# Graph attention over edges: the logits' sums on ScalarE, and a VectorE step that begins with both sums of z

## The chip, the cores and the metric

One core of a Trainium2 chip runs the whole program. The metric is device time in microseconds (us), the median of three executions.

## The reference, cut to what matters

Four graph networks follow one another over 2048 nodes, 512 features and 32768 edges sorted by destination. The change touches only the second, a graph attention of three rounds. Per round:

```python
xl = x @ Wl[k] + bl[k]
xr = x @ Wr[k] + br[k]
ef = ea2 @ We[k]
m = jax.nn.leaky_relu(xl[src2] + xr[dst2] + ef, SLOPE)
logit = m @ att[k]
alpha = _segment_softmax(logit, dst2, n)
out = jax.ops.segment_sum(xl[src2] * alpha[:, None], dst2, num_segments=n) + b_out[k]
```

## The kernel before, in words

`stage_attention_edges` runs once per round, so three times. Edges lie in 288 chunks of 128, one edge per partition, and two chunks with destinations in one tile of 128 nodes form a pair. A round has 144 pairs (`NP`). Each engine runs its own software pipeline over steps u: in its step it works on pairs of different age (the lags `L_S` = 1 to `L_ACC` = 6), in the order in which the code stands. Steps are unrolled by 8 (`UP`) inside a hardware loop, so an engine comes to a loop boundary every 8 steps, 18 times a round, and there `Tiles.of` (line 844) loads the tile numbers of the next 8 pairs into registers of that engine's sequencer. Waits on semaphores are written before each operation.

For a pair with halves e = 0 and 1:
- GpSimd gathers the rows xl[src] (512 wide, and in column `D` the linear part of the logit) into `c.G`.
- TensorE makes z = xr[dst] + ef in PSUM by three matmuls per half (lines 1073 to 1075); half e may begin when VectorE has read the half e of the pair before (`s_s`).
- VectorE's step: add(e) (line 1145) gives `S` = z + G; dot(e) (line 1149) gives the sum of max(S, 0) * att in `c.dot`. Two small operations turn the dots into logits: `lga` = 0.8 * dot + G[:, D] (line 1179) and `lg` = lga + lin (line 1190).
- ScalarE writes `masked`, the logit where the edge goes to the node of the column and about -1e30 elsewhere (lines 1121 and 1126); TensorE turns it (line 1062).
- VectorE takes `cmax` (the maximum over the turned 128x256, line 1157), `mnew` (1163), `diff` (1169), and keeps the new maximum in `MA` (1174).
- ScalarE makes `scale` and `PT` by exp (1111, 1113) with `rowsum`; TensorE turns PT (1082); ScalarE copies it to `Wt` (1105); TensorE multiplies it with G into PSUM (1091).
- VectorE rescales and adds: `ACC` = ACC * scale + PSUM (1185) and `den` = den * scale + rowsum (1193).

Of the kernel before, what the change touches and what calls it, by code (L numbers as in the profile page):

```python
# [9 lines left out]
ALU = mybir.AluOpType  # L10
ACT = mybir.ActivationFunctionType
# [3 lines left out]
N, D, E = 2048, 512, 32768  # L15
# [11 lines left out]
SLOPE = 0.2  # L27
# [5 lines left out]
UP = 8  # L33
NP = 144
PW = 5
HR = 3
PAIRS_AT = {0: 0, 2: 160 + 2, 3: 320 + 3, 6: 480 + 6}
# [10 lines left out]
def wait(eng, sem, value):  # L48

    if isinstance(value, int) and value <= 0:  # L50
        return
    eng.wait_ge(sem, value)
# [10 lines left out]
def back(k, u, lag, unroll=U):  # L63

    return k * unroll + (u - lag), (u - lag) % unroll, k + (u - lag) // unroll

def live(i, count):

    return not isinstance(i, int) or 0 <= i < count  # L70

def run_steps(eng, count, step, lag=0, unroll=U):

    peeled = max(1, -(-lag // unroll))
    for k in range(peeled):
        for u in range(unroll):
            step(k, u)
    with eng.Fori(peeled, count // unroll) as k:  # L80
        for u in range(unroll):
            step(k, u)
    for u in range(lag):
        step(count // unroll, u)

def tile_of(buf, t):

    return buf[:, t * D:(t + 1) * D] if isinstance(t, int) else buf[:, bass.ds(t * D, D)]

def col(buf, i, n=1):
    return buf[:, i * n:(i + 1) * n] if isinstance(i, int) else buf[:, bass.ds(i * n, n)]
# [872 lines left out]
def stage_attention_edges(nc, c, name, table, att, we):  # L966
# [10 lines left out]
    L_S, L_MSK, L_MT, L_EXP, L_AGG, L_ACC = 1, 2, 3, 4, 5, 6  # L977
# [4 lines left out]
    with nc.Block() as block:  # L982
        @block.sync
        def _(sp):
            sp.dma_start(c.attB[:, :], att.partition_broadcast(P)).then_inc(s_in, 16)
            for a in range(2):
                sp.dma_start(WeB[:, a, :], we[a, :].partition_broadcast(P)).then_inc(s_in, 16)
            for n in range(3):
                sp.dma_start(We32[2 * n:2 * n + 2, :], we).then_inc(s_in, 16)
# [32 lines left out]
    with nc.Block() as block:  # L1022
# [74 lines left out]
        @block.scalar  # L1097
        def _(act):
            def step(k, u):
                q, v, _ = back(k, u, L_AGG, UP)  # L1100
                b = v % 2
                if live(q, NP):
                    wait(act, s_pT, q + 1)
                    wait(act, s_agg, q - 1)
                    nc.scalar.activation(c.Wt[:, b, :], c.ps[:, B_W + b, 0:2 * P], ACT.Copy).then_inc(s_w, 1)  # L1105
                q, v, _ = back(k, u, L_EXP, UP)
                b = v % 2
                if live(q, NP):
                    wait(act, s_df, q + 1)
                    wait(act, s_den, q - 3)  # L1110
                    nc.scalar.activation(c.scale[:, v % 4:v % 4 + 1], c.diff[:, 2 * b:2 * b + 1], ACT.Exp)
                    wait(act, s_pT, q - 1)
                    nc.scalar.activation(c.PT[:, b, :], c.ps[:, B_M + b, 0:2 * P], ACT.Exp,
                                         bias=c.diff[:, 2 * b + 1:2 * b + 2],
                                         accum_out=c.rowsum[:, v % 4:v % 4 + 1]).then_inc(s_exp, 1)
                q, v, _ = back(k, u, L_MSK, UP)
                b = v % 2
                if live(q, NP):
                    wait(act, s_mT, q - 1)
                    for e in range(2):  # L1120
                        nc.scalar.activation(c.masked[:, b, e, :], c.iota[:, :], ACT.Abs,
                                             bias=col(c.nloc, q * 2 + e)).then_inc(s_abs, 1)
                    wait(act, s_lg, q + 1)
                    for e in range(2):
                        wait(act, s_abs, 2 * q + e + 1)
                        last = nc.scalar.activation(c.masked[:, b, e, :], c.masked[:, b, e, :], ACT.Identity, scale=-FAR,
                                                    bias=c.lg[:, 2 * b + e:2 * b + e + 1])
                    last.then_inc(s_msk, 1)
            run_steps(act, NP, step, lag=L_AGG, unroll=UP)

        @block.vector
        def _(dve):
            def step(k, u):
                j, v, r = back(k, u, L_S, UP)
                m, w, _ = back(k, u, L_MT, UP)
                q, x, _ = back(k, u, L_ACC, UP)
                tm, tq = of_max.of(k, u), of_sum.of(k, u)
                jv, mv, qv = live(j, NP), live(m, NP), live(q, NP)
                vb, mb, qb = v % 2, w % 2, x % 2

                def add(e):
                    wait(dve, s_z, 2 * j + e + 1)
                    wait(dve, s_dot, 2 * j + e - 1)
                    wait(dve, s_got[2 * v + e], 16 * (r + 1))
                    nc.vector.tensor_tensor(c.S[:, e, :], c.ps[:, B_Z + e, :], c.G[:, 2 * v + e, 0:D], ALU.add).then_inc(s_s, 1)  # L1145

                def dot(e):
                    wait(dve, s_s, 2 * j + e + 1)
                    nc.vector.scalar_tensor_tensor(c.S[:, e, :], c.S[:, e, :], 0.0, c.attB[:, :], ALU.max, ALU.mult,  # L1149
                                                   accum_out=c.dot[:, 2 * vb + e:2 * vb + e + 1]).then_inc(s_dot, 1)  # L1150
                if jv:
                    add(0)
                if mv:
                    cmax, mnew = c.cmax[:, mb:mb + 1], c.mnew[:, mb:mb + 1]
                    MA = c.MA[:, bass.ds(tm * 2, 2)]
                    wait(dve, s_mT, m + 1)
                    nc.vector.tensor_reduce(cmax, c.ps[:, B_M + mb, 0:2 * P], AX.X, ALU.max).then_inc(s_mx, 1)
                if jv:
                    add(1)
                if mv:  # L1160
                    wait(dve, s_mx, m + 1)
                    wait(dve, s_upd, m)
                    nc.vector.scalar_tensor_tensor(mnew, cmax, MA[:, 1:2], MA[:, 0:1], ALU.add, ALU.max).then_inc(s_mn, 1)
                if jv:
                    dot(0)
                if mv:
                    wait(dve, s_mn, m + 1)
                    wait(dve, s_exp, m - 1)
                    nc.vector.tensor_scalar(c.diff[:, 2 * mb:2 * mb + 2], MA, mnew, None, ALU.subtract).then_inc(s_df, 1)
                if jv:  # L1170
                    dot(1)
                if mv:
                    wait(dve, s_df, m + 1)
                    nc.vector.tensor_scalar(MA[:, 0:1], mnew, 0.0, None, ALU.add).then_inc(s_upd, 1)
                if jv:
                    G2 = c.G[:, 2 * v:2 * v + 2, D]
                    wait(dve, s_dot, 2 * j + 2)
                    wait(dve, s_lg, j)
                    nc.vector.scalar_tensor_tensor(c.lga[:, :], c.dot[:, 2 * vb:2 * vb + 2], 1.0 - SLOPE, G2,
                                                   ALU.mult, ALU.add).then_inc(s_lga, 1)  # L1180
                if qv:
                    den, acc = c.den[:, bass.ds(tq, 1)], tile_of(c.ACC, tq)
                    wait(dve, s_agg, q + 1)
                    wait(dve, s_acc, q)
                    nc.vector.scalar_tensor_tensor(acc, acc, c.scale[:, x % 4:x % 4 + 1], c.ps[:, B_O + qb, :],  # L1185
                                                   ALU.mult, ALU.add).then_inc(s_acc, 1)
                if jv:
                    wait(dve, s_lga, j + 1)
                    wait(dve, s_msk, j - 1)
                    nc.vector.tensor_tensor(c.lg[:, 2 * vb:2 * vb + 2], c.lga[:, :], col(c.lin, j, 2), ALU.add).then_inc(s_lg, 1)  # L1190
                if qv:
                    wait(dve, s_den, q)
                    nc.vector.scalar_tensor_tensor(den, den, c.scale[:, x % 4:x % 4 + 1], c.rowsum[:, x % 4:x % 4 + 1],
                                                   ALU.mult, ALU.add).then_inc(s_den, 1)
            of_max = Tiles(nc, dve, c.tiles_p, PAIRS_AT[L_MT], NP, L_MT, UP)
            of_sum = Tiles(nc, dve, c.tiles_p, PAIRS_AT[L_ACC], NP, L_ACC, UP)
            run_steps(dve, NP, step, lag=L_ACC, unroll=UP)

# [944 lines left out]
```

## Time and profile before

| | before |
|---|---|
| median of 3 executions | 6447.21 us (6446.82 to 6448.31) |
| the profiled execution, its own time | 6454.08 us |
| its span, first to last instruction | 6452.2 us |
| mean granted TensorE clock | 0.953 of full |
| busy: TensorE, VectorE, ScalarE, GpSimd | 79%, 72%, 38%, 51% of the span |

The profile is of one execution; times in it are us from the span's start, durations of one instruction often ns. A row of the timeline gives start, duration, engine, line, operation and out<-in; in square brackets stands how long the engine had been idle before it, and what released it ("issue": nothing that the profile shows). PE is TensorE, PEld its weight loads, DVE is VectorE, ACT ScalarE, POOL GpSimd; a name with q behind it is an engine's sequencer. Consecutive instructions of one engine overlap by their tails, so a step is best read from start to start.

### The profile page before, as it was taken

How to read it: one execution, taken by the hardware profiler on the slowest of the kernel's cores; microseconds unless marked ns; L12 is line 12 of the kernel's file. 1: busy time of each engine (PE TensorE's matmuls, PEld its weight loads, DVE VectorE, ACT ScalarE, POOL GpSimd, SP SyncE). 2: the span in 40 equal slices, each digit the busy share in tenths (PEclk: the TensorE clock that was granted, in tenths of full speed). 3: DMA queues.
4: the chain of work that ended last, by engine and by line, in shares of the span. 5: the costliest groups of instructions: out<-in, count | busy, mean ns of one | idle time of the engine just before them, and what ended most of it. 6: DMA issues, size and time to landing. Idle time of an engine off the chain costs nothing. (4 is left out here: it accounts for less than half of the span.)

```text
span 6452.2 us, 92323 instructions
## 1 busy us (share of the span) xinstructions
PE 5105.2 (79%) x17000; PEld 2839.5 (44%) x17001; DVE 4656.0 (72%) x11881; ACT 2427.3 (38%) x5285; POOL 3295.3 (51%) x3264
## 2 busy tenths in 40 slices
PE   0008988678888778887788866888866999999989
PEld 0007822234444344443344431232233777777754
DVE  5014477369999889998898987747732788888865
ACT  0004300124444234443344441010011888888854
POOL 4777477184443744445644425737702655555500
PEclk9999999789999999999999988999987999999999
DMA  4023277215554155552355536747723666666610
GB/s 135 28 93 136 97 222 208 82 60 149 144 146 131 50 143 145 141 147 70 104 146 145 143 108 177 208 132 209 208 71 105 147 131 131 131 131 130 131 62 25
DMA packets 334629, 823.38 MB, mean 128 GB/s; under 512 B 61426, under 2 KB 79218, under 8 KB 334276
## 3 DMA queue, kind: packets, MB, share of 16 engines
q0 software_dynamic: 211712, 596.42, 36.3%
q1 hardware_dynamic: 122820, 225.90, 10.7%
q8 instruction: 33, 0.54, 0.0%
q14 instruction: 64, 0.52, 0.0%
HBM read 722.36 MB, written 99.73 MB: 127 GB/s over the span
## 5 line engine op out<-in xcount | busy, mean ns | idle before, releaser
L1048 POOL DMA_INDIRECT G<-table_att,idx x864 | 823.2, 953 | 1106.6 <-PE ps L1091 950.3
L1091 PE MATMUL ps<-G,Wt 128*128 128x512 f32 x1728 | 853.6, 619 | 2.0 <-DVE ACC L1185 2.0
L878 PE MATMUL ps<-G,hot 128*128 128x512 f32 x1088 | 591.8, 633 | 207.3 <-DMA G<-table,idx 189.6
L815 POOL DMA_INDIRECT G<-table,idx x544 | 514.6, 946 | 372.3 <-ACT idx L803 206.5
L1145 DVE TENSOR_TENSOR S<-ps,G 128x512 f32<-128x512 f32 x864 | 589.7, 683 | 107.6 <-issue 89.4
L1073 PE MATMUL ps<-XRh,oT 128*128 x864 | 435.1, 504 | 291.9 <-DVE S L1145 217.0
L1149 DVE SCALAR_TENSOR_TENSOR S<-S,attB 128x512 f32<-128x512 f32 x864 | 598.1, 693 | 0.0
L1105 ACT ACTIVATE Wt<-ps 128x256 f32<-128x256 f32 x432 | 165.5, 383 | 1059.7 <-PE ps L1082 1059.5
L895 DVE TENSOR_TENSOR ACC<-ACC,ps 128x512 f32 x544 | 374.3, 688 | 197.7 <-PE ps L878 190.4
L1591 POOL DMA_INDIRECT X<-table_xr,idxr x272 | 431.7, 1587 | 96.4 <-issue 79.6
L1583 POOL DMA_INDIRECT X<-table,idxl x272 | 271.9, 1000 | 369.9 <-PE ps L1604 304.7
L1614 PE MATMUL ps<-W2h,hTh 128*128 128x512 f32 x1088 | 450.5, 414 | 0.0
L878 PEld LDWEIGHTS ps<-G,hot 128*128 128x128 f32 x1088 | 164.5, 189 | 634.6 <-DVE ACC L895 363.6
L1616 PE MATMUL ps<-W2h,hTl 128*128 128x512 f32 x1088 | 427.4, 393 | 0.0
L1615 PE MATMUL ps<-W2l,hTh 128*128 128x512 f32 x1088 | 426.9, 392 | 0.0
L1091 PEld LDWEIGHTS ps<-G,Wt 128*128 128x128 f32 x1728 | 313.9, 203 | 230.5 <-issue 230.1
L803 ACT ACTIVATE idx<-rec 128x4 int32 (+1 forms) x204 | 42.0, 207 | 989.8 <-DMA G<-table,idx 643.2
L378 PE MATMUL ps<-ident,ea 128*128 128x128 f32 x272 | 69.2, 431 | 420.2 <-DVE ea L465 408.7
L1073 PEld LDWEIGHTS ps<-XRh,oT 128*128 128x128 f32 x864 | 164.7, 191 | 531.6 <-issue 366.1
L1075 PE MATMUL ps<-WeR,eT 128*128 128x512 f32 x864 | 355.2, 411 | 0.0
L1074 PE MATMUL ps<-XRl,oT 128*128 x864 | 351.3, 407 | 0.0
L1271 PE MATMUL ps<-W,xT 128*128 128x512 f32 x768 | 347.3, 607 | 2.0 <-DVE out L1345 2.0
(314 smaller groups left out, 12332.0 us busy)
## 6 DMA issues: line engine op xcount, KB each, us to landing
oT<-hots_turned SPq DMA_DIRECT2D x216, 256.0 KB
hots_turned<-hTs SPq DMA_DIRECT2D x72, 256.0 KB
attrs_turned<-eTs SPq DMA_DIRECT2D x68, 256.0 KB, 2.0
eT<-attrs_turned SPq DMA_DIRECT2D x136, 128.0 KB, 3.0
G<-table_att,idx POOLq DMA_INDIRECT x864, 3.4
table_att<-out SPq DMA_DIRECT2D x48, 260.0 KB, 2.0
by_dst<-pads SPq DMA_DIRECT2D x17, 560.0 KB, 7.1
wide<-by_dst SPq DMA_DIRECT2D x1, 9520.0 KB
```

The costliest lines, as they stand in the source:

```text
L815: pool.indirect_dma_start(out=c.G[:, u, 0:width], out_offset=None, in_=table, in_offset=bass.IndirectOffsetOnAxis(ap=c.idx[:, u:u + 1], ax ...
L878: nc.tensor.matmul(c.ps[:, u, :], c.hot[:, u, :], c.G[:, u, 0:D], start=True, stop=True).then_inc(s.used, 1)
L895: nc.vector.tensor_tensor(acc, acc, c.ps[:, slot, :], ALU.add).then_inc(s_add, 1)
L1048: pool.indirect_dma_start(out=c.G[:, v, 0:TW], out_offset=None, in_=table, in_offset=bass.IndirectOffsetOnAxis(ap=c.idx16[:, v:v + 1], axis=0)
L1073: nc.tensor.matmul(z, o, tile_of(c.XRh, t), start=True, stop=False)
L1091: last = nc.tensor.matmul(c.ps[:, B_O + b, :], c.Wt[:, b, e * P:(e + 1) * P], c.G[:, 2 * v + e, 0:D], start=(e == 0), stop=(e == 1))
L1145: nc.vector.tensor_tensor(c.S[:, e, :], c.ps[:, B_Z + e, :], c.G[:, 2 * v + e, 0:D], ALU.add).then_inc(s_s, 1)
L1149: nc.vector.scalar_tensor_tensor(c.S[:, e, :], c.S[:, e, :], 0.0, c.attB[:, :], ALU.max, ALU.mult, accum_out=c.dot[:, 2 * vb + e:2 * vb + ...
L1591: pool.indirect_dma_start(out=c.SG[:, v, :], out_offset=None, in_=table_xr, in_offset=bass.IndirectOffsetOnAxis(ap=c.idxr[:, v:v + 1], axi ...
L1614: nc.tensor.matmul(o, h, c.W2h[:, b * D:(b + 1) * D], start=(b == 0), stop=False)
L1615: nc.tensor.matmul(o, h, c.W2l[:, b * D:(b + 1) * D], start=False, stop=False)
L1616: last = nc.tensor.matmul(o, c.hTl[:, v % 2, b * P:(b + 1) * P], c.W2h[:, b * D:(b + 1) * D], start=False, stop=(b == KD - 1))
```

## The change

Three things are edited. The logits' two small sums (`lga`, `lg`) move from VectorE to ScalarE, as two operations of one column each. The rescaling of `den` moves to ScalarE too, at the end of its step, so ScalarE also loads tile numbers. And VectorE's step is ordered anew: add(0), add(1), cmax, mnew, dot(0), diff, dot(1), MA, ACC.

```diff
@@ ScalarE
                     wait(act, s_df, q + 1)
                     wait(act, s_den, q - 3)
+                    wait(act, s_acc, q - 3)
...
-                    wait(act, s_lg, q + 1)
+                    wait(act, s_dot, 2 * q + 2)
+                    wait(act, s_lg, 2 * q)
+                    for e in range(2):
+                        nc.scalar.activation(c.lga[:, e:e + 1], c.dot[:, 2 * b + e:2 * b + e + 1], ACT.Identity,
+                                             scale=1.0 - SLOPE, bias=c.G[:, 2 * v + e, D:D + 1]).then_inc(s_lga, 1)
+                    for e in range(2):
+                        wait(act, s_lga, 2 * q + e + 1)
+                        nc.scalar.activation(c.lg[:, 2 * b + e:2 * b + e + 1], c.lga[:, e:e + 1], ACT.Identity,
+                                             bias=col(c.lin, q * 2 + e)).then_inc(s_lg, 1)
                     for e in range(2):
                         wait(act, s_abs, 2 * q + e + 1)
+                        wait(act, s_lg, 2 * q + e + 1)
...
-            run_steps(act, NP, step, lag=L_AGG, unroll=UP)
+                q, v, _ = back(k, u, L_ACC, UP)
+                t = of_den.of(k, u)
+                if live(q, NP):
+                    den = c.den[:, bass.ds(t, 1)]
+                    wait(act, s_exp, q + 1)
+                    wait(act, s_den, q)
+                    nc.scalar.activation(den, den, ACT.Identity, scale=c.scale[:, v % 4:v % 4 + 1],
+                                         bias=c.rowsum[:, v % 4:v % 4 + 1]).then_inc(s_den, 1)
+            of_den = Tiles(nc, act, c.tiles_p, PAIRS_AT[L_ACC], NP, L_ACC, UP)
+            run_steps(act, NP, step, lag=L_ACC, unroll=UP)
@@ VectorE
                 def dot(e):
                     wait(dve, s_s, 2 * j + e + 1)
+                    wait(dve, s_lga, 2 * (j - 2) + e + 1)
...
                 if jv:
                     add(0)
+                    add(1)
                 if mv:
...
                     nc.vector.tensor_reduce(cmax, c.ps[:, B_M + mb, 0:2 * P], AX.X, ALU.max).then_inc(s_mx, 1)
-                if jv:
-                    add(1)
-                if mv:
                     wait(dve, s_mx, m + 1)
...
-                if jv:
-                    G2 = c.G[:, 2 * v:2 * v + 2, D]
-                    wait(dve, s_dot, 2 * j + 2)
-                    wait(dve, s_lg, j)
-                    nc.vector.scalar_tensor_tensor(c.lga[:, :], c.dot[:, 2 * vb:2 * vb + 2], 1.0 - SLOPE, G2,
-                                                   ALU.mult, ALU.add).then_inc(s_lga, 1)
...
-                if jv:
-                    wait(dve, s_lga, j + 1)
-                    wait(dve, s_msk, j - 1)
-                    nc.vector.tensor_tensor(c.lg[:, 2 * vb:2 * vb + 2], c.lga[:, :], col(c.lin, j, 2), ALU.add).then_inc(s_lg, 1)
-                if qv:
-                    wait(dve, s_den, q)
-                    nc.vector.scalar_tensor_tensor(den, den, c.scale[:, x % 4:x % 4 + 1], c.rowsum[:, x % 4:x % 4 + 1],
-                                                   ALU.mult, ALU.add).then_inc(s_den, 1)
```

```order
L1145 TENSOR_TENSOR S<-ps,G 128x512
L1157 TENSOR_REDUCE cmax<-ps 128x1
L52 REGISTER_ALU
L1145 TENSOR_TENSOR S<-ps,G 128x512
L1163 ISA
L1163 SCALAR_TENSOR_TENSOR mnew<-cmax,MA 128x1
```

Here an add stands between cmax and mnew. The same step of the kernel before goes on, past the two dots, with

```order
L1174 TENSOR_SCALAR MA<-mnew 128x1
L1179 SCALAR_TENSOR_TENSOR lga<-dot,G 128x2
L1185 ISA
L1185 SCALAR_TENSOR_TENSOR ACC<-ACC,scale,ps 128x512
L52 REGISTER_ALU
L1190 ISA
L1190 TENSOR_TENSOR lg<-lga,lin 128x2
L1193 ISA
L1193 SCALAR_TENSOR_TENSOR den<-den,scale,rowsum 128x1
```

Three of these five operations, lga, lg and den, are the ones that the change takes off this engine.

VectorE at the same place of the changed kernel, the whole step (line numbers are those of the changed kernel):

```order
L1164 TENSOR_TENSOR S<-ps,G 128x512
L52 REGISTER_ALU
L1164 TENSOR_TENSOR S<-ps,G 128x512
L1178 TENSOR_REDUCE cmax<-ps 128x1
L1181 ISA
L1181 SCALAR_TENSOR_TENSOR mnew<-cmax,MA 128x1
L1169 SCALAR_TENSOR_TENSOR S,dot<-S,attB 128x512
L1187 TENSOR_SCALAR diff<-MA,mnew 128x2
L1169 SCALAR_TENSOR_TENSOR S,dot<-S,attB 128x512
L1192 TENSOR_SCALAR MA<-mnew 128x1
L1197 ISA
L1197 SCALAR_TENSOR_TENSOR ACC<-ACC,scale,ps 128x512
```

The second add has moved ahead of cmax, mnew stands directly behind cmax whose result it needs, and lga, lg and den are gone, with the waits that the sequencer held for lg and den.

ScalarE, one step of the kernel before:

```order
L1105 ACTIVATE Wt<-ps 128x256
L1111 ACTIVATE scale<-diff 128x1
L1113 ACTIVATE PT,rowsum<-ps,diff 128x256
L1121 ACTIVATE masked<-iota,nloc 128x128 x2
L1126 ACTIVATE masked<-masked,lg 128x128 x2
```

The second part of masked follows directly on the first, and needs lg from VectorE.

ScalarE, the first step behind a loop boundary of the changed kernel, where it loads tile numbers too:

```order
L1105 ACTIVATE Wt<-ps 128x256
L1112 ACTIVATE scale<-diff 128x1
L1114 ACTIVATE PT,rowsum<-ps,diff 128x256
L1122 ACTIVATE masked<-iota,nloc 128x128 x2
L1127 ACTIVATE lga<-dot,G 128x1 x2
L1131 ACTIVATE lg<-lga,lin 128x1 x2
L1136 ACTIVATE masked<-masked,lg 128x128 x2
L844 TENSOR_LOAD tiles_p
L1145 ISA
L1145 ACTIVATE den<-den,rowsum,scale 128x1
```

Four operations of one column stand between the two parts of masked, and one behind them.

## Rows read from the trace of the kernel before

**Rows 1.** Windows: busy us (instructions) per engine, granted clock, over 16 loop iterations.

```profile
1464.00:2053.00 589.00, 526.88 (x1792) 289.94 (x1792) 538.54 (x1792) 267.50 (x1024) 248.89 (x289) 0.97 0.53 146
```

**Rows 2.** Timeline of VectorE, one step inside an iteration (dot(0), mnew, diff, MA left out).

```profile
1703.03 0.68 DVE L1145 TENSOR_TENSOR S<-ps,G 128x512 f32<-128x512 f32 x1
...
1703.65 0.42 DVE L1157 TENSOR_REDUCE cmax<-ps 128x1 f32<-128x256 f32 x1
...
1703.99 0.68 DVE L1145 TENSOR_TENSOR S<-ps,G 128x512 f32<-128x512 f32 x1
...
1705.46 0.70 DVE L1149 SCALAR_TENSOR_TENSOR S<-S,attB 128x512 f32<-128x512 f32 x1
...
1706.20 0.16 DVE L1179 SCALAR_TENSOR_TENSOR lga<-dot,G 128x2 f32<-128x2 f32 x1
...
1706.40 0.75 DVE L1185 SCALAR_TENSOR_TENSOR ACC<-ACC,scale,ps 128x512 f32 x1
...
1707.07 0.15 DVE L1190 TENSOR_TENSOR lg<-lga,lin 128x2 f32<-128x2 f32 x1
1707.14 0.21 DVE L1193 SCALAR_TENSOR_TENSOR den<-den,scale,rowsum 128x1 f32 x1
1707.27 0.68 DVE L1145 TENSOR_TENSOR S<-ps,G 128x512 f32<-128x512 f32 x1
```

**Rows 3.** Timeline of TensorE, the same step.

```profile
1703.86 0.49 PE L1073 MATMUL ps<-XRh,oT 128*128 x1 [0.25 <-DVE S L1145]
...
1704.72 0.50 PE L1073 MATMUL ps<-XRh,oT 128*128 x1
...
1705.74 1.88 PE L1091 MATMUL ps<-G,Wt 128*128 128x512 f32 x4
...
1707.46 0.38 PE L1062 MATMUL ps<-ident,masked 128*128 128x128 f32 x2
...
1708.09 0.49 PE L1073 MATMUL ps<-XRh,oT 128*128 x1 [0.25 <-DVE S L1145]
```

**Rows 4.** Timeline of ScalarE, the same step.

```profile
1705.94 0.38 ACT L1105 ACTIVATE Wt<-ps 128x256 f32<-128x256 f32 x1 [2.14 <-PE ps L1082]
1706.22 0.19 ACT L1111 ACTIVATE scale<-diff 128x1 f32<-128x1 f32 x1
...
1707.35 0.69 ACT L1126 ACTIVATE masked<-masked,lg 128x128 f32<-128x128 f32 x2
```

**Rows 5.** Timeline of VectorE and TensorE around a loop boundary.

```profile
1719.12 0.75 DVE L1185 SCALAR_TENSOR_TENSOR ACC<-ACC,scale,ps 128x512 f32 x1
...
1721.69 0.69 DVE L1145 TENSOR_TENSOR S<-ps,G 128x512 f32<-128x512 f32 x1 [1.62 <-issue]
...
1722.52 0.49 PE L1073 MATMUL ps<-XRh,oT 128*128 x1 [1.96 <-DVE S L1145]
...
1728.17 0.42 DVE L1157 TENSOR_REDUCE cmax<-ps 128x1 f32<-128x256 f32 x1 [1.50 <-PE ps L1062]
```

**Rows 6.** Tile-number loads there: durations min/median/max ns, first and last start.

```profile
L844 DVEq TENSOR_LOAD <-tiles_p x2: 594/595/596, 1720.0 to 1720.8; - x2
```

**Rows 7.** Windows, as rows 1, of the stretch after that boundary.

```profile
1723.90:1727.50 3.60, 3.60 (x8) 1.85 (x8) 2.63 (x11) 2.09 (x8) 0.00 (x0) 0.54 0.25 75
```

**Rows 8.** VectorE's idle time ahead of line 1145, whole trace: us, times.

```profile
  issue: 89.4, 54
```

**Rows 9.** VectorE's idle time ahead of line 1157, whole trace: us, times.

```profile
  PE ps L1062: 62.5, 46
```

**Rows 10.** Timeline: TensorE behind the first boundary of rounds one and two.

```profile
1464.94 0.49 PE L1073 MATMUL ps<-XRh,oT 128*128 x1 [1.54 <-DVE S L1145]
...
2318.08 0.49 PE L1073 MATMUL ps<-XRh,oT 128*128 x1 [1.57 <-DVE S L1145]
```

**Rows 11.** Timeline of VectorE in a later stage: an operation that needs the one before.

```profile
4286.76 0.75 DVE L2034 SCALAR_TENSOR_TENSOR S<-ps,dis,row 128x512 f32<-128x512 f32 x1 [2.74 <-PE ps L633]
4287.66 0.49 DVE L2035 TENSOR_SCALAR ACC<-S,dis 128x512 f32 x1 [0.15 <-DVE S L2034]
```

More of the change, by code:

```diff
@@ L1174, in step @@
                     nc.vector.tensor_scalar(MA[:, 0:1], mnew, 0.0, None, ALU.add).then_inc(s_upd, 1)
-                if jv:
-                    G2 = c.G[:, 2 * v:2 * v + 2, D]
-                    wait(dve, s_dot, 2 * j + 2)
-                    wait(dve, s_lg, j)
-                    nc.vector.scalar_tensor_tensor(c.lga[:, :], c.dot[:, 2 * vb:2 * vb + 2], 1.0 - SLOPE, G2,
-                                                   ALU.mult, ALU.add).then_inc(s_lga, 1)
                 if qv:
-                    den, acc = c.den[:, bass.ds(tq, 1)], tile_of(c.ACC, tq)
+                    acc = tile_of(c.ACC, tq)
                     wait(dve, s_agg, q + 1)
```

## The prediction

> **What bounds the kernel now.** I read the busy table by windows first, then the timelines of one step, then the waits. Over 16 loop iterations of a round, 128 steps in 589.0 us, VectorE is busy 538.5 us and TensorE 526.9 us, 91% and 89%; ScalarE has 267.5 us of work [rows 1]. So a step costs 4.60 us on average and two engines are nearly full. The timelines say how they are tied.
>
> Inside an iteration VectorE's step lasts 1707.27 - 1703.03 = 4.24 us, start to start, with no idle time in brackets: it runs back to back [rows 2]. TensorE does its step of 1708.09 - 1703.86 = 4.23 us with 0.25 us of idle time ahead of z0, in which it waits for add(0) [rows 3]. There is a second tie. z1 starts at 1704.72, 0.73 us behind add(1), which stands behind cmax; then come the turned PT, the aggregation at 1705.74 and the turned masked from 1707.46 to 1707.84, for which the next cmax waits. From cmax at 1703.65 round this loop to 1707.84 are 4.19 us, and the next cmax, 0.62 us behind the add(0) of 1707.27, comes at 1707.89 [rows 2, 3]. So VectorE's own work and the loop cmax, add(1), z1, aggregation, masked, cmax are equal to within 0.05 us: work taken off VectorE alone would gain nothing, and the order of add(1) matters as much as the three small operations.
>
> The rest of the 4.60 us is at the loop boundary. There VectorE stops for 1.62 us with no releaser (54 times, 89.4 us in all) [rows 5, 8], while its sequencer makes two tile-number loads of 0.59 us each [rows 6]. TensorE then idles 1.96 us; from 1723.9 to 1727.5 its granted clock is 0.54, that is nearly all at 1.2 GHz instead of 2.4; it comes late with masked, and cmax waits 1.50 us [rows 5, 7]. Such waits of cmax sum to 62.5 us, 46 times, six of them of some 0.75 us at the starts of rounds; so 40 lasting 58 us belong to boundaries [rows 9].
>
> **The change, part by part.** There are 3 x 144 = 432 pairs and 54 boundaries.
>
> Removed from VectorE's step: the slot of lga, 1706.40 - 1706.20 = 0.20 us; of lg, 0.07; of den, 1707.27 - 1707.14 = 0.13 [rows 2]. Together 0.40 us.
>
> Moved: add(1) ahead of cmax. Its own slot stays, but it no longer covers the result of cmax, which mnew needs. Today the slot of cmax is 1703.99 - 1703.65 = 0.34 us and its duration 0.42 [rows 2]. A dependent operation with an address in a register and a wait that the sequencer holds, as mnew has, is seen in a later stage: it starts 4287.66 - 4286.76 = 0.90 us behind one of 0.75 us, so 0.15 us behind its end [rows 11]. The slot of cmax becomes 0.42 + 0.15 = 0.57 us, 0.23 more. From below, a next operation starts 0.04 us behind the end of the last (lga ends 1706.36, ACC starts 1706.40 [rows 2]): 0.46, 0.12 more. I take 0.23, since the row of 0.15 has the same kind of wait, and 0.02 for the dot behind mnew, whose two waits the sequencer then has to catch up with (0 to 0.10). VectorE's step: 4.24 - 0.40 + 0.25 = 4.09 us, bounds 3.96 to 4.17.
>
> Can the others follow? TensorE's own step is at most 4.23 - 0.25 = 3.98 us [rows 3]. And the loop of before is cut: z1 now waits only for an add(1) that starts 0.6 us behind add(0), and can follow z0 at once, 0.86 us behind it. From add(0): z0 at 0.83, z1 at 1.69 at the latest, aggregation at 2.71, masked done at 4.81; cmax is due at 4.09 + 1.22 = 5.31. That leaves 0.50 us of slack where there was 0.05. So the whole 0.15 us of VectorE counts: 432 x 0.15 = 65 us (bounds 30 to 121).
>
> Added on ScalarE: five operations of one column per step. ScalarE's step is now from Wt at 1705.94 to the end of masked at 1708.04, 2.10 us, and it idles 2.14 [rows 4]. An operation of one column takes 0.19 us (scale) [rows 4], one of 128 columns 0.69 for two, overlapping [rows 4]; so each of the five lies between 0.1 and 0.4 us, and with two dependent hand-overs of at most 0.15 I add 1.1 us, at most 2.3. The step becomes 3.2 us of 4.09. Queued behind them are masked, then the next Wt. masked is wanted by TensorE one step later (the ones ending 1708.04 are turned at about 1711.7, one step after those of 1707.46 [rows 3, 4]), so 1.1 us more fits into 3.6. The dots it waits for are there: dot(1) starts at 1705.46 and lasts 0.70 [rows 2], the first lga would stand at 1707.35. Its tile-number load of 0.59 us falls once in 8 steps into the remaining 0.9 us. Cost: nothing, as long as ScalarE's step stays under 4.09. The new waits (dot for the lga of two pairs before, scale for ACC of some pairs before) are for work whole steps old. GpSimd's gathers are released by the aggregation as before.
>
> The price of these five, by the Trainium skill, "ScalarE: Activation LUTs", "What ACT_TABLE_LOAD costs": 186 ns and 0.833 ns per column, and 93 ns more for each pointer operand, thus about 0.28 us for lga and lg and 0.37 for den; that would make 1.5 us in a row, still hidden.
>
> At the boundary: the loads start 0.88 us behind ACC (1719.12 to 1720.0), the next add(0) 1.69 us behind the first load [rows 5, 6]. Between ACC and the loads the sequencer has lg and den with their held waits, and it reaches ACC late since lga waits for the dot's sum just ahead (ACC starts 0.04 us behind the end of lga although it does not need it [rows 2]). Without them ACC can be handed over while dot(1) runs, and the loads begin up to 0.7 us earlier. The stop then shrinks from 1.70 us over a normal slot to 1.1; bounds 1.6 (only the work for lg and den gone) and 0.95. Gain 54 x 0.6 = 32 us (5 to 40).
>
> The clock: TensorE's idle time at a boundary shrinks with the stop, from 1.96 to some 1.3 us. In this trace 40 boundaries with 1.9 us and more were followed by the late cmax, and at two with 1.54 and 1.57 us none was [rows 10]: they were the first of rounds one and two. So some of the 40 vanish; I take 24 to stay. Each costs less: today 1.50 us with 0.05 of slack, so TensorE is 1.55 late; with 0.50 of slack 1.05. 58 - 24 x 1.05 = 33 us gained; from 58 (all gone) to 16 (all 40 stay).
>
> Sum: 65 + 32 + 33 = 130 us. 6454.1 - 130 = 6324 for a profiled execution; the profiled one lies 6.9 us above the median of the runs, so the median goes to **6317 us**, 2% faster. A measurement of this kernel tells about 0.2%, 13 us, from no change.
>
> **The rivals.**
> - *The sequencer gains nothing at the boundary and every slow clock stays.* For it: the loads themselves are untouched, and two boundaries are thin evidence. Then 65 + 5 + 16 = 86 us: 6361; with the dependent pair at its upper price (30 instead of 65) 6396.
> - *The dependent pair costs nothing.* Then 0.40 us of each step is gained: 432 x 0.40 = 173, with 32 and 33 gives 6209. The Trainium skill says so in "VectorE: DVE Perf Modes", "The DRAIN you can't avoid": the semaphore between two operations "costs nothing extra here". Against it stands 0.15 us of idle time between the two [rows 11]. With the lower price of 0.12 and all slow clocks gone it is 121 + 32 + 58 = 211: 6236.
> - *ScalarE becomes the bound: slower.* If each of the five costs its full duration and a hand-over, 0.39 + 0.15, the step is 2.10 + 2.7 = 4.8 us, and masked and Wt pace everything. It decides from 4.60 us a step, the average of today, that is from 0.50 us for each of the five. Price: 8 steps and a load of 0.59 are 39.0 us instead of 36.8, over 54 iterations 119 us more: 6566. For it: the skill's rule in "ScalarE: Activation LUTs", "Rules for kernel authors", to do adds and multiplies on VectorE and not on ScalarE. Against it: 0.19 us for scale, and 2.14 us idle per step [rows 4].
> - *No change.* TensorE's loop holds after all, because the slack of 0.50 us is not there: then only the boundary moves, within some 10 us: 6440.
>
> **How the numbers follow.** Forecast (6270 to 6360) 0.60; faster than that 0.14; the small gain, 6360 to 6434, 0.16; no change 0.04; slower 0.06. Faster 0.90, same 0.04, slower 0.06. The range takes the forecast and the near halves of its two neighbours: 6236, the sum of the lower price with all slow clocks gone, to 6390.
>
> **What would show each step.** Inside an iteration add(0) to add(0) at 4.09 us, cmax to mnew at 0.57, no idle time of cmax; z1 directly behind z0. ScalarE's idle time ahead of Wt near 0.9 us, still released by the turned PT. VectorE's idle time at the boundary near 1.1 us instead of 1.62, fewer than 40 waits of cmax for masked, near 1.0 each, and a mean granted clock above 0.953. The prediction is wrong if VectorE waits for ScalarE anywhere (mnew late, ACC late), if the aggregation waits for Wt, or if the hand-over cmax to mnew takes over 0.4 us, which eats the gain of the step.

## The result and the profile after

The changed kernel takes **6262.75 us** (median of four runs, 6259.88 to 6264.64); the kernel before, run beside it, 6447.01 (6444.42 to 6448.31). The ratio is 0.9714, 95% interval 0.9697 to 0.9731: 184 us less, where 130 were forecast. The time lies inside the stated range of 6236 to 6390 us. The profiled span is 6260.1 us instead of 6452.2, and the mean granted clock 0.964 instead of 0.953.

Three words stand for the same things throughout: a *slot* is the time from the start of an operation to the start of the next one on its engine, the *stop* is VectorE's idle time at a loop boundary, and a *late cmax* is a cmax that waits for the turned masked.

First the window that answers to [rows 1], 128 steps (16 loop iterations). Behind the length stand the busy times of TensorE, its weight loads, VectorE, ScalarE and GpSimd, then the granted clock, the DMA engines' busy share and GB/s:

```profile
1458.00:1992.00 534.00, 486.83 (x1794) 289.32 (x1793) 491.03 (x1408) 409.12 (x1666) 257.83 (x288) 1.00 0.56 160
```

A step costs 534.0 / 128 = 4.17 us on average instead of 4.60. ScalarE's work rose from 267.5 to 409.1 us in the same number of steps, 1.11 us a step, which is the 1.1 that the five added operations were given. The granted clock is 1.00 throughout.

VectorE's timeline, one step inside an iteration, as [rows 2]:

```profile
1700.61 1.28 DVE L1164 TENSOR_TENSOR S<-ps,G 128x512 f32<-128x512 f32 x2
1701.81 0.41 DVE L1178 TENSOR_REDUCE cmax<-ps 128x1 f32<-128x256 f32 x1
1702.41 0.22 DVE L1181 SCALAR_TENSOR_TENSOR mnew<-cmax,MA 128x1 f32<-128x1 f32 x1 [0.20 <-DVE cmax L1178]
...
1703.29 0.69 DVE L1169 SCALAR_TENSOR_TENSOR S<-S,attB 128x512 f32<-128x512 f32 x1
1703.90 0.15 DVE L1192 TENSOR_SCALAR MA<-mnew 128x1 f32 x1
1703.97 0.74 DVE L1197 SCALAR_TENSOR_TENSOR ACC<-ACC,scale,ps 128x512 f32 x1
1704.62 1.28 DVE L1164 TENSOR_TENSOR S<-ps,G 128x512 f32<-128x512 f32 x2
1705.82 0.41 DVE L1178 TENSOR_REDUCE cmax<-ps 128x1 f32<-128x256 f32 x1
```

The step is 1704.62 - 1700.61 = 4.01 us (forecast 4.09, before 4.24). The one idle time in it is the new one: mnew stands 0.20 us, waiting for the cmax directly ahead. The slot of cmax is now 1702.41 - 1701.81 = 0.60 us (0.57 forecast, 0.34 before).

TensorE's timeline of the same step, as [rows 3]:

```profile
1701.43 0.49 PE L1073 MATMUL ps<-XRh,oT 128*128 x1 [0.23 <-DVE S L1164]
...
1702.23 0.40 PE L1073 MATMUL ps<-XRh,oT 128*128 x1
...
1703.14 1.88 PE L1091 MATMUL ps<-G,Wt 128*128 128x512 f32 x4
...
1704.86 0.38 PE L1062 MATMUL ps<-ident,masked 128*128 128x128 f32 x2
...
1705.45 0.49 PE L1073 MATMUL ps<-XRh,oT 128*128 x1 [0.21 <-DVE S L1164]
```

z1 now follows z0 directly, 0.80 us behind it. The turned masked is done at 1705.24, and cmax wants it at 1705.82: 0.58 us of slack where there was 0.05 (0.50 forecast).

ScalarE's timeline of the same step, as [rows 4]:

```profile
1700.71 0.47 ACT L1127 ACTIVATE lga<-dot,G 128x1 f32<-128x1 f32 x2
1701.11 0.48 ACT L1131 ACTIVATE lg<-lga,lin 128x1 f32<-128x1 f32 x2
...
1702.11 0.37 ACT L1145 ACTIVATE den<-den,rowsum,scale  x1
1703.34 0.38 ACT L1105 ACTIVATE Wt<-ps 128x256 f32<-128x256 f32 x1 [0.86 <-PE ps L1082]
```

Still 0.86 us idle ahead of Wt, released by the turned PT (about 0.9 forecast). den takes 0.37 us with its two operands of one column; by the Trainium skill, "ScalarE: Activation LUTs", "What ACT_TABLE_LOAD costs", 186 ns and 93 more for each pointer make 0.37, and the row agrees.

VectorE and TensorE around a loop boundary, as [rows 5]:

```profile
1690.66 0.74 DVE L1197 SCALAR_TENSOR_TENSOR ACC<-ACC,scale,ps 128x512 f32 x1
1692.44 0.69 DVE L1164 TENSOR_TENSOR S<-ps,G 128x512 f32<-128x512 f32 x1 [1.04 <-issue]
...
1693.28 0.49 PE L1073 MATMUL ps<-XRh,oT 128*128 x1 [1.35 <-DVE S L1164]
```

The loads there, as [rows 6]:

```profile
L844 DVEq TENSOR_LOAD <-tiles_p x2: 594/602/610, 1690.8 to 1691.5; - x2
```

They begin 0.14 us behind the start of ACC instead of 0.88. The idle time of each of VectorE's lines over the whole trace, as [rows 8, 9] (the last columns: busy us and mean ns, then idle us ahead of the line and what ended most of it):

```profile
L1164 DVE TENSOR_TENSOR S<-ps,G 128x512 f32<-128x512 f32 x864 | 554.4, 682 | 77.7 <-issue 57.5 <-DMA G<-table_att,idx 20.1
...
L1178 DVE TENSOR_REDUCE cmax<-ps 128x1 f32<-128x256 f32 x432 | 178.4, 413 | 3.2 <-PE ps L1062 3.1
...
L1181 DVE SCALAR_TENSOR_TENSOR mnew<-cmax,MA 128x1 f32<-128x1 f32 x432 | 94.9, 220 | 88.9 <-DVE cmax L1178 88.9
```

No line of VectorE's step waits for ScalarE. The stops fell from 89.4 to 57.5 us in all, the late cmax from 62.5 to 3.1. With 0.22 or 0.23 us less in each of 432 steps (95 to 99 us), 32 at the stop and 59 of late cmax, 186 to 190 of the 192 us between the spans are placed.

### The profile page after: what moved, and what is told of

It reads as the page before. It is cut to its first block and busy times, and to the rows that moved or that the text cites. A ratio compares the mean times of both kernels' runs of the same rounds, so it can differ in the third digit from the quotient of the medians.

```text
span 6260.1 us, 94328 instructions
## 1 busy us (share of the span) xinstructions
PE 4966.8 (79%) x17000; PEld 2833.5 (45%) x17001; DVE 4506.0 (72%) x10585; ACT 2904.0 (46%) x7446; POOL 3328.2 (53%) x3264
## 5 line engine op out<-in xcount | busy, mean ns | idle before, releaser
L1048 POOL DMA_INDIRECT G<-table_att,idx x864 | 850.3, 984 | 894.8 <-PE ps L1091 738.1
L1091 PE MATMUL ps<-G,Wt 128*128 128x512 f32 x1728 | 814.4, 594 | 0.9 <-DVE ACC L1197 0.9
L878 PE MATMUL ps<-G,hot 128*128 128x512 f32 x1088 | 592.8, 635 | 206.1 <-DMA G<-table,idx 190.9
L1164 DVE TENSOR_TENSOR S<-ps,G 128x512 f32<-128x512 f32 x864 | 554.4, 682 | 77.7 <-issue 57.5
L1073 PE MATMUL ps<-XRh,oT 128*128 x864 | 386.7, 448 | 238.0 <-DVE S L1164 163.3
L1091 PEld LDWEIGHTS ps<-G,Wt 128*128 128x128 f32 x1728 | 294.8, 190 | 210.1 <-issue 210.1
L937 PE MATMUL ps<-G,hot 128*128 128x512 f32 x544 | 295.0, 634 | 66.9 <-DMA G<-in_x_dram,idx 57.9
```

Of the source, the lines that this page charges most:

```text
L878: nc.tensor.matmul(c.ps[:, u, :], c.hot[:, u, :], c.G[:, u, 0:D], start=True, stop=True).then_inc(s.used, 1)
L1048: pool.indirect_dma_start(out=c.G[:, v, 0:TW], out_offset=None, in_=table, in_offset=bass.IndirectOffsetOnAxis(ap=c.idx16[:, v:v + 1], axis=0)
L1073: nc.tensor.matmul(z, o, tile_of(c.XRh, t), start=True, stop=False)
L1091: last = nc.tensor.matmul(c.ps[:, B_O + b, :], c.Wt[:, b, e * P:(e + 1) * P], c.G[:, 2 * v + e, 0:D], start=(e == 0), stop=(e == 1))
```

## The experiments

Each was timed in three rounds beside the kernel before, whose median in the three groups of runs was 6444.52, 6442.75 and 6445.71 us. Ratios are to it, with a 95% interval; differences to the changed kernel are to its 6262.75 us, so they carry the few us by which these groups differ.

**The order alone, on the kernel before.**

```diff
                 if jv:
                     add(0)
+                    add(1)
                 if mv:
                     ... cmax ...
-                if jv:
-                    add(1)
```

> The kernel before with only the new order: add(1) directly behind add(0), mnew directly behind cmax; lga, lg and den stay on VectorE. If VectorE's own work sets the step once the loop through add(1) is cut, the step grows by the hand-over cmax to mnew, from 4.24 to 4.49 us, the stop at a boundary stays at 1.65 us and the late cmax falls from 1.5 to about 0.6 us: about 6510 us, slower than before. Rival, that the order is what gains (the loop through add(1) was the bound): step 4.24 or less and shorter waits of cmax, 6420 us or less.

Measured: 6521.06 us, ratio 1.0116 (1.0099 to 1.0133), slower by 77 us. Its VectorE:

```profile
1698.98 1.28 DVE L1145 TENSOR_TENSOR S<-ps,G 128x512 f32<-128x512 f32 x2
...
1700.79 0.22 DVE L1162 SCALAR_TENSOR_TENSOR mnew<-cmax,MA 128x1 f32<-128x1 f32 x1 [0.20 <-DVE cmax L1158]
...
1703.46 1.28 DVE L1145 TENSOR_TENSOR S<-ps,G 128x512 f32<-128x512 f32 x2
...
1707.99 1.28 DVE L1145 TENSOR_TENSOR S<-ps,G 128x512 f32<-128x512 f32 x2
```

The first of these steps is 4.48 us, the second 4.53, and 4.53 is the usual one: the median over the middle iterations of the three rounds, where the kernel before has 4.25. So a step is 0.28 to 0.29 us longer; the forecast had 0.25 for this part (0.23 and 0.02). That is 121 to 125 us. Of these 49 come back, since the late cmax fell to 13.4 us, and 72 to 76 remain, where 77 were measured.

**The moved operations alone, in the old order.** On the changed kernel, add(1) goes back behind cmax.

```diff
                 if jv:
                     add(0)
-                    add(1)
                 if mv:
                     ... cmax ...
+                if jv:
+                    add(1)
```

> The changed kernel with the old order on VectorE: add(0), cmax, add(1), mnew, dots; lga, lg and den on ScalarE. If the loop cmax, add(1), z1, aggregation, masked, cmax holds, the step inside an iteration stays at 4.2 us with VectorE waiting about 0.4 us for masked in each step; that idle time then swallows part of the stop at the boundary, and the slow clock there goes: about 6317 us. Rival, VectorE's work alone counts: step 3.8 us, 6165 us. Rival, nothing is gained without the order: 6430 us or more.

Measured: 6316.26 us, 0.9798 (0.9781 to 0.9814), 54 us above the changed kernel. Its line of cmax, columns as in the lines of VectorE above:

```profile
L1177 DVE TENSOR_REDUCE cmax<-ps 128x1 f32<-128x256 f32 x432 | 182.8, 423 | 145.3 <-PE ps L1062 145.3
```

and the start of z1 in one of its steps, 0.73 us behind the start of add(1):

```profile
1704.74 0.50 PE L1073 MATMUL ps<-XRh,oT 128*128 x1 [0.39 <-DVE S L1164]
```

cmax now waits for masked in 366 of 432 steps, 0.40 us each, and TensorE waits for add(1): this is the loop cmax, add(1), z1, aggregation, masked, and it holds the step at 4.22 us although VectorE is relieved of three operations. What these gain without the order lies at the boundary: the stops fell from 89.4 to 57.1 us, no long wait of cmax follows them, and cmax does not wait in the first step of an iteration. The operations alone gain 128 us, the order alone loses 77, together they gain 182 (all three against this group's 6444.52). The order is worth having only once the operations are off.

**One more operation at the boundary.** On the changed kernel, VectorE adds two constants, 512 columns, ahead of the first add of an iteration; nobody uses the result.

```diff
+                if u == 0 and jv:
+                    nc.vector.tensor_tensor(c.pad[:, :], c.attB[:, :], c.attB[:, :], ALU.add)
                 if jv:
                     add(0)
```

> The changed kernel with one more VectorE operation of 512 columns (about 0.61 us) ahead of add(0) in the first step of each iteration; its result is used by nobody. TensorE's idle time at the boundary is then back near 1.9 us. If the length of that idle time decides over the slow clock, the late cmax comes back at some 40 of 54 boundaries with about 1.0 us each: 33 + 40 = 73 us more than the changed kernel, 6336 us. Rival, the slow clock went for another reason (the shorter step, TensorE fuller): only the 33 us, 6296 us, cmax not waiting.

Measured: 6286.49 us, 0.9753 (0.9737 to 0.9770), 24 us above the changed kernel. At a boundary, VectorE and TensorE:

```profile
1694.88 0.69 DVE L1172 TENSOR_TENSOR pad<-attB 128x512 f32<-128x512 f32 x1 [0.76 <-issue]
...
1696.31 0.49 PE L1073 MATMUL ps<-XRh,oT 128*128 x1 [1.66 <-DVE S L1164]
```

TensorE's idle time is 1.66 us here and up to 1.8 in the third round, not the 1.9 that the run was to reach: about 0.3 us of the operation's slot of 0.61 lies in the loads' shadow, and VectorE's idle time ahead of it is 0.76 us instead of 1.04. cmax waits 6.9 us in all, 7 times. The granted clock is 1.00 from 1694 to 1702 us; three boundaries of the third round, at 1.8 us, are followed by the lower clock.

**Two operations there.** The same edit with two of them.

> As the run with the longer stop, but with two VectorE operations of 512 columns ahead of the first add(0) of an iteration. One of them left TensorE idle for 1.66 us at the boundary, with the granted clock at 1.00 behind it; two make it about 2.25 us. If the length of that idle time decides, the slow clock and the late cmax come back at most of the 54 boundaries: 2 x 0.5 x 54 = 55 us for the operations and 40 to 54 us for cmax, 6260 + 100 = 6360 us. Rival, that the new step keeps the clock up whatever the stop: 6315 us and cmax not waiting.

Measured: 6328.09 us, 0.9821 (0.9804 to 0.9837). Two boundaries of its trace, TensorE and the next cmax:

```profile
1700.89 0.49 PE L1073 MATMUL ps<-XRh,oT 128*128 x1 [2.26 <-DVE S L1164]
...
1706.42 0.43 DVE L1181 TENSOR_REDUCE cmax<-ps 128x1 f32<-128x256 f32 x1 [0.96 <-PE ps L1062]
...
1771.50 0.49 PE L1073 MATMUL ps<-XRh,oT 128*128 x1 [2.26 <-DVE S L1164]
```

and the windows behind them, columns as in [rows 1]:

```profile
1701.00:1705.00 4.00, 4.00 (x11) 2.51 (x12) 3.72 (x12) 1.91 (x9) 0.62 (x1) 0.67 0.44 133
1770.00:1774.00 4.00, 2.50 (x10) 1.79 (x11) 3.72 (x10) 1.31 (x6) 1.92 (x2) 1.00 0.52 146
```

The same idle time of 2.26 us is followed by a clock of 0.67 once and of 1.00 another time. Over the whole trace cmax waits for masked only 18 times, 20.1 us, though all 54 boundaries have the longer stop. The 6328 us lie between the 6360 expected and the 6315 of the rival. The length of TensorE's idle time is therefore not all that decides.

**One operation there, on the kernel before.** The first of these two edits, made on the old kernel.

> The kernel before with one more VectorE operation of 512 columns ahead of add(0) at each boundary, so that TensorE idles about 2.4 us there instead of 1.96. If the length of that idle time alone decided over the slow clock, all 54 boundaries would have the late cmax instead of 40: 25 to 33 us for the operation and 20 us for cmax, 6443 + 50 = 6493 us. Rival, what decides is also where in time the idle falls: the late cmax does not grow in number, or shrinks, and the time is 6475 us or less.

Measured: 6477.35 us, 1.0052 (1.0036 to 1.0069), 32 us above. At one boundary:

```profile
1721.29 0.49 PE L1073 MATMUL ps<-XRh,oT 128*128 x1 [2.29 <-DVE S L1145]
...
1726.89 0.42 DVE L1159 TENSOR_REDUCE cmax<-ps 128x1 f32<-128x256 f32 x1 [1.46 <-PE ps L1062]
```

The late cmax rose from 46 times and 62.5 us to 54 times and 73.7. The lower clock followed about 48 of 54 boundaries at 2.3 us, where it followed 42 at 2.0 to 2.1; in the new kernel about 14 at 2.3. But the added operation also shifts every boundary in time, and the kernel before, without it, has boundaries with the same idle time and no lower clock. This is one, TensorE and the window behind it:

```profile
1612.60 0.49 PE L1073 MATMUL ps<-XRh,oT 128*128 x1 [1.96 <-DVE S L1145]
...
1614.00:1617.50 3.50, 3.17 (x13) 1.70 (x11) 3.36 (x13) 2.09 (x8) 0.35 (x1) 1.00 0.30 80
```

The idle time is the 1.96 us of [rows 5], the work behind it is the same, and the clock is 1.00 where [rows 7] have 0.54. There are seven such boundaries, with 1.95 us or more.

**The loads later, on the kernel before.** Both tile-number loads are written behind cmax and add(1), where VectorE has queued work that covers part of them.

```diff
-                tm, tq = of_max.of(k, u), of_sum.of(k, u)
                 ...
                 if jv:
                     add(1)
+                tm, tq = of_max.of(k, u), of_sum.of(k, u)
                 if mv:
+                    MA = c.MA[:, bass.ds(tm * 2, 2)]
```

> The kernel before with one edit: VectorE's two tile-number loads issued behind cmax and add(1), ahead of mnew, instead of at the start of the step. If the stop (89 us) and the late cmax behind the slow clock (58 us) both hang on these loads, they go, and some 20 to 30 us come back as a late mnew: 6445 - 120 = 6325 us, with steps of 4.24 us otherwise. Rival, that the slow clock has another cause: cmax keeps waiting at most boundaries and only 60 to 90 us are gained, 6370 us.

Measured: 6346.37 us, 0.9852 (0.9836 to 0.9869), 96 us faster than the kernel before, by the place of two loads of 0.59 us. Its lines of VectorE:

```profile
L1144 DVE TENSOR_TENSOR S<-ps,G 128x512 f32<-128x512 f32 x864 | 589.5, 683 | 27.6 <-DMA G<-table_att,idx 18.5 <-issue 9.0
...
L1155 DVE TENSOR_REDUCE cmax<-ps 128x1 f32<-128x256 f32 x432 | 181.5, 420 | 3.4 <-PE ps L1062 3.2
...
L1163 DVE SCALAR_TENSOR_TENSOR mnew<-cmax,MA 128x1 f32<-128x1 f32 x432 | 91.4, 212 | 38.6 <-issue 37.4 <-DVE cmax L1155 1.2
```

There are 80 us less of stops, 37 paid ahead of mnew, and 59 less of late cmax, 102 us together where 96 were measured. The granted clock from 1440 to 2000 us is 1.00, where it is 0.96 in the kernel before.

**The loads later, on the changed kernel**, behind cmax:

> The changed kernel with VectorE's two tile-number loads issued behind cmax instead of at the start of the step. The sequencer has handed over both adds and cmax by then and would be held for cmax's result anyway. If the stop of 1.06 us at a boundary is these loads standing in nobody's shadow, it falls to 0.4 us or less: 35 to 57 us less than the changed kernel, about 6217 us. Rival, the sequencer is itself held at the adds' waits and the loads come no earlier than cmax's end: then mnew is late by up to 1.2 us in those steps and the time stays at 6260 us or above.

Measured: 6226.84 us, 0.9663 (0.9647 to 0.9679), 36 us below the changed kernel. No stop is left ahead of the adds; mnew's wait rose from 88.9 to 116.0 us.

**A dot between the dependent pair.** On the changed kernel the order becomes add(0), add(1), cmax, dot(0), mnew, dot(1), diff, ACC, MA.

```diff
                     ... cmax ...
+                if jv:
+                    dot(0)
                 if mv:
                     ... mnew ...
                 if jv:
-                    dot(0)
+                    dot(1)
                 ... diff, ACC, MA ...
```

> The changed kernel with dot(0) between cmax and mnew, dot(1) between mnew and diff, and MA behind ACC, so that no operation of VectorE stands directly behind the one whose result it needs. If the 0.20 us of idle time ahead of mnew (88.9 us in all) is only the hand-over, the step falls from 4.02 to about 3.77 us (TensorE's own is near 3.65): 432 x 0.25 = 108 us less than the changed kernel, 6155 us. Rival: diff now comes 0.5 us later, ScalarE's scale and PT wait for it, and TensorE or ScalarE becomes the bound: 6220 us or more.

Measured: 6155.70 us, 0.9554 (0.9538 to 0.9570), 107 us below the changed kernel. Its step:

```profile
1700.77 0.74 DVE L1195 SCALAR_TENSOR_TENSOR ACC<-ACC,scale,ps 128x512 f32 x1
...
1702.68 0.41 DVE L1177 TENSOR_REDUCE cmax<-ps 128x1 f32<-128x256 f32 x1
1703.02 0.68 DVE L1169 SCALAR_TENSOR_TENSOR S<-S,attB 128x512 f32<-128x512 f32 x1
1703.62 0.21 DVE L1184 SCALAR_TENSOR_TENSOR mnew<-cmax,MA 128x1 f32<-128x1 f32 x1
...
1704.50 0.74 DVE L1195 SCALAR_TENSOR_TENSOR ACC<-ACC,scale,ps 128x512 f32 x1
```

From ACC to ACC are 3.73 us, 0.28 less than 4.01, so 121 us. The slot of cmax is 1703.02 - 1702.68 = 0.34 us again instead of 0.60, which is 0.26 of the 0.28: all but 0.02 us is the pair taken apart, though MA moved too. mnew, with the same address in a register and the same held wait, now starts with no delay. 21 us go back at the boundary, where the stops rose from 57.5 to 78.5 in all.

**Both together**: the dot between, and both loads behind cmax.

> The two edits together: dot(0) between cmax and mnew, and the two tile-number loads behind cmax. If both gains hold, the stop is gone too, but the loads can delay dot(0) by some 0.5 us, since the sequencer no longer has a hold in which to hide them: about 6125 us. Rival: the loads cost as much behind cmax as at the start of the step, no better than with dot(0) between alone, 6155 us.

Measured: 6129.13 us, 0.9514 (0.9499 to 0.9530). The stop now stands ahead of dot(0): 45.2 us, 54 times.

**The loads apart.** From there, the load for mnew goes behind dot(0), that for ACC behind dot(1).

```diff
-                tm, tq = of_max.of(k, u), of_sum.of(k, u)
                 if jv:
                     dot(0)
+                tm = of_max.of(k, u)
                 ...
                 if jv:
                     dot(1)
+                tq = of_sum.of(k, u)
```

> The run with dot(0) between and late loads, with the two loads taken apart: the tile numbers for mnew are loaded behind dot(0), those for ACC behind dot(1). In that run the loads held up dot(0) by 0.85 us at each of 54 boundaries (45.2 us in all). Behind the dots each load of 0.6 us has an operation of 0.6 us in front of it that runs meanwhile, so most of it goes: about 6090 us. Rival, TensorE is the bound by then (its step is near 3.65 us), and only part shows: 6115 us or above.

Measured: **6095.21 us**, 0.9456 (0.9441 to 0.9472), the fastest of all: 168 us below the changed kernel and 350 below the one before. Windows, columns as in [rows 1], of a stretch of its first round:

```profile
1458.00:1934.00 476.00, 471.69 (x1763) 284.80 (x1762) 473.56 (x1387) 415.96 (x1638) 263.49 (x285) 1.00 0.60 177
```

Of 476 us VectorE is busy 473.6 and TensorE 471.7: the stop is gone, and both engines have hardly any idle time. ScalarE, with the five operations on it, has still 60 us to spare.

**den back on VectorE**, all else as changed:

> The changed kernel with den back on VectorE behind ACC (one of the three operations that moved). By its slot of 0.13 us: 432 x 0.13 = 56 us more than the changed kernel, and up to 0.2 us at each boundary since the sequencer has its held wait ahead of the loads, 10 us: 6328 us. Rival, that what gained was only to get rid of lga's wait: 6290 us or less.

Measured: 6319.42 us, 0.9807 (0.9790 to 0.9823), 57 us above the changed kernel. The step is 4.16 us and the stop is as in the changed kernel:

```profile
1703.35 1.28 DVE L1155 TENSOR_TENSOR S<-ps,G 128x512 f32<-128x512 f32 x2
...
1707.38 0.21 DVE L1191 SCALAR_TENSOR_TENSOR den<-den,scale,rowsum 128x1 f32 x1
1707.51 0.69 DVE L1155 TENSOR_TENSOR S<-ps,G 128x512 f32<-128x512 f32 x1
```

den is worth its slot of 0.13 us, 432 times, and nothing at the boundary.

**lga and lg back on VectorE**, den on ScalarE, all else as changed:

> The changed kernel with lga and lg back on VectorE, den still on ScalarE. By their slots, 0.20 + 0.07, and what the slots beside them shrank by in the changed kernel (0.08): 432 x 0.31 = 134 us more; and since lga waits for the dot ahead of it, the sequencer comes late to ACC and to the loads, so the stop at the boundary is back near 1.5 us, 25 us: 6262 + 160 = 6420 us. Rival, the hold at lga costs nothing and the boundary keeps its 1.06 us: 6390 us.

Measured: 6464.14 us, 1.0031 (1.0019 to 1.0042): 201 us above the changed kernel, and slower than the one before. Its step:

```profile
1712.30 0.68 DVE L1159 SCALAR_TENSOR_TENSOR S<-S,attB 128x512 f32<-128x512 f32 x1
1712.91 0.15 DVE L1182 TENSOR_SCALAR MA<-mnew 128x1 f32 x1
1713.03 0.16 DVE L1187 SCALAR_TENSOR_TENSOR lga<-dot,G 128x2 f32<-128x2 f32 x1
1713.24 0.75 DVE L1193 SCALAR_TENSOR_TENSOR ACC<-ACC,scale,ps 128x512 f32 x1
1713.90 0.15 DVE L1198 TENSOR_TENSOR lg<-lga,lin 128x2 f32<-128x2 f32 x1
1713.97 0.68 DVE L1155 TENSOR_TENSOR S<-ps,G 128x512 f32<-128x512 f32 x1
```

From dot(1) to add(0) are 1.67 us; in the changed kernel they are 1.33. The two slots of 0.21 and 0.07 account for 0.28 of the 0.34; MA's slot, with lga behind it, grew from 0.07 to 0.12. That lga waits for the sum of dot(1) is a likely reason and not shown by itself. Besides that the stops are back to 85.2 us and the late cmax to 19.7, in 39 waits of about 0.5 us. That is 147 + 28 + 17 = 192 of the 201 us, and it settles where the shorter stop came from: not from den, but from lga and lg. The first load starts 0.77 us behind ACC here, 0.28 with den back and 0.14 in the changed kernel.

One table of the terms, in us (step: add(0) to add(0), or ACC to ACC, inside an iteration; stop: total ahead of add(0); late cmax: total of the trace):

| kernel | time | step | stop | late cmax |
|---|---|---|---|---|
| before | 6447 | 4.24 | 89.4 | 62.5 |
| order alone | 6521 | 4.53 | 89.0 | 13.4 |
| operations alone | 6316 | 4.22, of it 0.40 waits of cmax | 57.1 | 145.3 |
| changed | 6263 | 4.01 | 57.5 | 3.1 |
| changed, den back | 6319 | 4.16 | 57.1 | 3.3 |
| changed, lga and lg back | 6464 | 4.36 | 85.2 | 19.7 |
| changed, dot between | 6156 | 3.73 | 78.5 | 4.2 |

## Why the prediction came out as it did

The sign, the stated range and the three sources of the gain held; of the three terms one had the right size and two were too small. The 6263 us lie 7 us outside the forecast (6270 to 6360) that had a chance of 0.60, in the part that had 0.14.

- **Two tied bounds.** Right inside an iteration. Taking work off VectorE alone leaves 145.3 us of waits in the old loop and a step of 4.22 us, and the order alone makes the step longer by 0.28. The sentence that work taken off VectorE alone would gain nothing is wrong for the kernel: it gained 128 us, by way of the boundary.
- **The step, 65 us forecast, 95 measured.** The hand-over from cmax to mnew was priced at 0.15 us of delay and 0.02 for the dot; it is 0.20 to 0.21, and add(0) to dot(1) grew from 2.43 to 2.68 us, the 0.25 of the forecast. The mis-sized term is what was removed: slots of 0.20, 0.07 and 0.13 us were taken, 0.40; from dot(1) to the next add(0) the time fell from 1.81 to 1.33, 0.48. The last experiment shows most of the missing 0.08 us on a neighbour: with lga behind it, MA's slot is 0.05 us longer.
- **The rival that the dependent pair costs nothing.** It did not come true: 88.9 us of waits, 432 times. The Trainium skill says in "VectorE: DVE Perf Modes", "The DRAIN you can't avoid", of eight copies in a row, that a semaphore after each costs nothing extra; here mnew, which reads the result directly ahead of it, stands 0.20 us, and a dot between the two gives 0.26 us back in the slot of cmax. For this pair the measurement decides against it. What part of the 0.20 us is the dependence and what the register in the address is not separated; the held wait alone, with a dot between, causes no idle time.
- **The boundary, 32 us forecast, 32 measured.** The stop was put at 1.1 us and is 1.06 (57.5 / 54). The reason given, that the sequencer reaches ACC and the loads earlier without the held waits, is shown by the loads' start 0.14 us behind ACC instead of 0.88, and by the stop's return when lga and lg come back. den was named with lg among the held waits, and has no part in it: with den back the stops sum to 57.1 us.
- **The late cmax, 33 us forecast, 59 measured.** The idle time of TensorE was put at 1.3 us and is 1.35, but I let 24 of 40 slow stretches stay, and none stayed behind the boundaries inside the rounds. The step that failed is that guess: the rows of before at 1.5 us without one were better evidence than it gave them, and in the runs 1.66 us in the changed kernel brings almost none either. The count was slightly off as well: 42 late cmaxes of over 1 us, 59.6 us in all, belong to boundaries, and four of some 0.7 us to the starts of rounds, and seven boundaries of the trace with the same idle time had no slow stretch.
- **ScalarE.** Right: 1.11 us more a step, 0.86 us idle left, no wait of VectorE for it. The Trainium skill's rule to do adds and multiplies on VectorE ("ScalarE: Activation LUTs", "Rules for kernel authors") would have kept these on the engine that sets the pace; here an addition of one column is dearer on ScalarE (0.20 us a slot for lga against 0.10 of VectorE's per half) and still the better place, since ScalarE had 2.14 us free.

The two shortfalls, 30 and 26 us, are about the 54 us by which the kernel is faster than forecast.

## What to carry to other kernels

When two engines are equally full, look for the loop that ties them before taking work off one: here the order alone lost 77 us, the operations alone gained 128, and the two together gained 182. Price a small operation not by its slot but by what its wait does to the ones around it and to the sequencer, which may have loads of its own to do at the end of the loop. Put an independent operation between a result of one column and its reader, and register loads behind long queued operations: these two alone were worth another 168 us.

## What the runs showed of the hardware beyond what was expected

- A load of tile numbers into the sequencer's registers takes 0.59 us, and how long it stops the engine goes by what is queued ahead of it. In the old kernel two of them in a row left VectorE idle for 1.62 us at the start of a step and for about 0.7 (37.4 us in 54) behind cmax and add(1); with one behind each dot no stop of this kind was left. Moving them in the old kernel gained 96 us, some 59 of it as late cmax, with a granted clock of 1.00 instead of 0.96 in the first round.
- The granted clock does not go by the length of the idle time alone. In the old kernel it fell to its lower level, 1.2 GHz, behind 1.96 to 2.1 us of idle time at 42 of 54 boundaries and not at seven others of the same length and the same work, and behind 2.3 us at about 48. In the changed kernel 2.3 us brought it at about 14, with 0.67 and 1.00 in two windows behind the same length; with only the order changed 2.4 to 2.6 us brought it at about 25; with lga and lg back 2.2 to 2.3 us were followed by most of 39 waits of cmax. Where in time the idle falls may be what else decides; no run here varied that alone.
- A mnew that reads the cmax directly ahead of it stands 0.20 us; with one dot between, it does not stand at all.
